# Graph attention layer on one core: fc_b brought in by a filling load, x added to it by a DMA from GpSimd's queue

## The chip, the core and the metric

The kernel runs on one core of a Trainium2 chip. TensorE (PE) multiplies matrices, VectorE (DVE), ScalarE (ACT) and GpSimd (POOL) work element by element, SyncE (SP) issues the DMAs of the kernel before. The time is the device time of one execution in microseconds; it was 1860.34 us in the median of 3 runs (1859.16 to 1862.06).

## The reference

8192 rows of 512 numbers, a 0/1 matrix `adj` of 8192 x 8192, and one layer:

```python
h = _layernorm(x, ln1_g, ln1_b)
Wh = h @ W                                   # 8192 x 64
e = f_src[:, None] + f_dst[None, :]          # f = Wh @ a, then leaky relu, slope 0.2
att = jax.nn.softmax(jnp.where(adj > 0, e, MASK_VAL), axis=1)
x = x + (att @ Wh) @ fc_w.T + fc_b
h2 = _layernorm(x, ln2_g, ln2_b)
m = jax.nn.gelu(h2 @ fc1_w.T + fc1_b, approximate=False)   # 1024 wide
return x + m @ fc2_w.T + fc2_b
```

The change concerns one term: `x + fc_b`, which must lie in a buffer before the attention's result is added to it.

## The kernel before, in words

After a first stage (layernorm, `Wh`, the factors of the softmax; about 130 us) the 8192 rows go in 16 blocks of 512. A block is a loop of 32 steps q. In a step, SP loads a tile of `adj` (512 KB, a ring of 4, line 325), DVE compares and masks it (`sign`, L705, two instructions; `mask_sign`, L717), ACT turns the signs into two masks (L524, L525), and PE multiplies the masks with the weights (L898, L899, L908). DVE writes the sign of step q+1 right behind the mask of step q.

Beside this the MLP of the rows of earlier blocks runs in halves of 16 steps c (256 rows, two tiles t of 128 rows; n counts the halves). The step at which each engine does a piece stands in tables at the top: PE does `fc` (L932, the attention's output projection) at c 5 and 9; DVE adds it to the rows and takes the statistics (`rows_and_stats`, L764 to L772) at `X2_AT` = 8 and 11; GpSimd takes the power -1/2 of the variance (L442) at the same steps; DVE normalises at 10 and 12; PE transposes, runs fc1 (L954) and fc2 (L970) for the eight slices h of the hidden width at `FC1_AT` and `FC2_AT`; ACT takes the GELU (L532, L534); GpSimd subtracts (`m_lo`, L447) at `SPLIT_AT` = 2, 4, 5, 5, 8, 12, 12, 12; DVE adds the MLP's result to the rows at c 15 (`finish_rows`, L790).

The rows live in two slots `x2[0]` and `x2[1]` (512 KB each). In each half one slot is turned over: SP stores it (L378, c 5, waits `y_made`), waits for the store to land (`out_done`), and loads the next x into it (L386, c 6). GpSimd then adds `fc_b`, held broadcast in `fcb_bc`, in two instructions (L437, c 6, waits `x_in`), and DVE's L764 waits for those by `xb_made`.

All engines take their instructions in the order written; a wait holds everything behind it on its engine. On GpSimd, in each half, the order is: `m_lo` of h 0 to 3, the two adds, L442 of tile 0, `m_lo` of h 4, L442 of tile 1, `m_lo` of h 5, 6, 7. On SP the load of the tile of step q waits until DVE has masked step q - 4.

Of the kernel before, what the change touches and what calls it, by code (L numbers as in the profile page):

```python
# [57 lines left out]
HI_AT = (11, 14)  # L58
LO_AT = (12, 15)
Y_AT = 15  # L60
STORE_AT = 5
LOAD_AT = 6
BIAS_AT = 6
HALF = NQ // NS
WT = NT // 4

# [5 lines left out]
BIAS3_AT = 16  # L72
STAGE2_AT = 21
FC2_PREP_AT = 22
FCB_AT = 30


def gat_layer(nc, x, adj_tiles, w, w_t, a, fc_wt, fc_b, ln1_g, ln1_b, ln2_g, ln2_b,
# [9 lines left out]
    with ctx:  # L88
# [6 lines left out]
        def sem(name):  # L95
            return ctx.enter_context(nc.semaphore(name))
# [61 lines left out]
        xn = part(38, 2)  # L158
        tmp = xn
        gl = part(40, 2).rearrange("p (r n) -> p r n", r=2)  # L160
        fcb_bc = part(42, 2)
        row3 = c_bc[0:3, :]
        tail3 = part(24, 1).bitcast(BF16)[0:3, :]
        bias3 = part(44, 1).bitcast(BF16)
# [41 lines left out]
        full0_made = sem("full0_made")  # L206
        full_made = sem("full_made")
        row3_in = sem("row3_in")
        fcb_in = sem("fcb_in")
        carrier = sem("carrier")  # L210
        consts_set = sem("consts_set")
        prep_chain = sem("prep_chain")
# [43 lines left out]
        den_read = sem("den_read")  # L256
        comb_made = sem("comb_made")
        comb_free = sem("comb_free")
        x_in = [sem("x_in0"), sem("x_in1")]
        xb_made = sem("xb_made")  # L260
        bias_chain = sem("bias_chain")
        bias3_made = sem("bias3_made")
        den_col = sem("den_col")
# [40 lines left out]
        def _(sp):  # L304
# [34 lines left out]
            def block_sp(ib, par, attn, steps):  # L339
                first = isinstance(ib, int) and ib == 0  # L340
                for q in range(NQ):
# [13 lines left out]
                    if first and q == ROW3_AT:  # L355
                        sp.wait_ge(sac_out, 48)
                        sp.dma_start(row3, fc2_b.broadcast_to([3, D])).then_inc(row3_in, 16)
                    if first and q == FCB_AT:
                        sp.wait_ge(stage2_read, 2)
                        sp.dma_start(fcb_bc, fc_b.broadcast_to([P, D])).then_inc(fcb_in, 16)  # L360
                    if attn and q == 3 * NQ // 4:
                        if first:
                            sp.wait_ge(bias3_made, 1)
# [11 lines left out]
                    if c == STORE_AT and has_store(ib, half):  # L375
# [2 lines left out]
                        sp.dma_start(out[bass.ds(ib - 2, 1), :, half * TS:(half + 1) * TS]  # L378
                                     .rearrange("g p t d -> (g p) t d"), x2[odd]
                                     ).then_inc(out_done[odd], 16)  # L380
                    if c == LOAD_AT and front:
                        if has_store(ib, half):

                            sp.wait_ge(out_done[odd], (ib - 1) * 16)
                            sp.sem_inc(carrier, 1)
                        sp.dma_start(x2[odd], x[bass.ds(ib - 1, 1), :, half * TS:(half + 1) * TS]  # L386
                                     .rearrange("g p t d -> (g p) t d")
                                     ).then_inc(x_in[odd], 16)

            blocks(sp, block_sp)  # L390
            for n in range(2 * NB - 2, 2 * NB):
# [8 lines left out]
        def _(pool):  # L400
# [24 lines left out]
            def block_pool(ib, par, attn, steps):  # L425
                for half in range(NS):
                    back, front = steps[half]
                    n = 2 * ib - 3 + half
                    odd = half % 2
                    for c in range(HALF):  # L430
                        if front and c == BIAS_AT:

                            if isinstance(ib, int) and ib == 1:
                                pool.wait_ge(fcb_in, 16)
                            pool.wait_ge(x_in[odd], ib * 16)
                            for t in range(TS):
                                pool.tensor_tensor(x2[odd][:, t, :], x2[odd][:, t, :], fcb_bc, ALU.add  # L437
                                                   ).then_inc(xb_made, 1)
                        for t in range(TS):
                            if front and c == X2_AT[t]:  # L440
                                pool.wait_ge(var2, n * TS + (TS + t + 1))
                                pool.tensor_tensor(rstd[:, t:t + 1], var_eps[:, t:t + 1],  # L442
                                                   minus_half[:, t:t + 1], ALU.pow).then_inc(rstd2, 1)
                        for h in range(HT):
                            if back and c == SPLIT_AT[h]:
                                pool.wait_ge(gelu_made, n * HT + (h + 3))
                                pool.tensor_tensor(m_lo[:, h % 2, :], gl[:, h % 2, :],  # L447
                                                   m_hi[:, h % 2, :].bitcast(F32), ALU.subtract
                                                   ).then_inc(m_made, 1)
# [98 lines left out]
        def _(dve):  # L548
# [172 lines left out]
            def epilogue(ib, q):  # L721
# [2 lines left out]
                e = ib * EPI_CHAIN  # L724
                if q == 0:
                    dve.wait_ge(attn_ps, ib + 1)
                    dve.wait_ge(ac_in, ib * 32 + 32)
                    dve.wait_ge(comb_free, ib + 1)
                    dve.tensor_tensor(comb, a_bc, ps_pos[:, :], ALU.mult).then_inc(epi_chain, 1)
                    dve.tensor_tensor(tmp, c_bc, ps_neg[:, :], ALU.mult).then_inc(epi_chain, 1)  # L730
                    dve.wait_ge(epi_chain, e + 1)
                    h = P // 2
                    dve.tensor_tensor(a_bc[0:h, :], a_bc[0:h, :], ps_den[0:h, :], ALU.mult).then_inc(den_parts, 1)
                    dve.tensor_tensor(a_bc[h:P, :], c_bc[h:P, :], ps_den[h:P, :], ALU.mult).then_inc(den_parts, 1)
# [20 lines left out]
                    dve.wait_ge(comb_made, ib + 1)  # L755
                    dve.sem_inc(ac_free, 1)

            def rows_and_stats(n, half, t):

                slot, tile = x2[half][:, t, :], TS * half + t  # L760
                c = n * (TS * MLP_CHAIN) + t * MLP_CHAIN
                dve.wait_ge(xb_made, n * TS + (t + 1))
                dve.wait_ge(fc_ps, n * TS + (t + 1))
                dve.scalar_tensor_tensor(out=slot, in0=ps_x[:, :], scalar=rden[:, tile:tile + 1], in1=slot,  # L764
                                         op0=ALU.mult, op1=ALU.add).then_inc(x2_made, 1)
# [26 lines left out]
            def block_dve(ib, par, attn, steps):  # L792
# [4 lines left out]
                for q in range(NQ):  # L797
# [13 lines left out]
                    for t in range(TS):  # L811
                        if front and c == LO_AT[t]:
                            low_half(n + 1, t)
                        if front and c == X2_AT[t]:
                            rows_and_stats(n + 1, half, t)
                        if front and c == XN_AT[t]:
                            normalise(n + 1, half, t)
                    if back and c == Y_AT:
# [220 lines left out]
```

## Time and profile before

| | |
|---|---|
| device time, median of 3 runs | 1860.34 us (1859.16 to 1862.06) |
| device time of the profiled execution | 1859.51 us |
| its span | 1857.7 us |
| PE busy | 1708.7 us, 92% |
| DVE busy | 1588.4 us, 86% |
| ACT busy | 1299.7 us, 70% |
| POOL busy | 474.1 us, 26% |
| granted TensorE clock, mean | 0.958 |
| bytes moved by DMA | 339.04 MB, mean 183 GB/s |
| GpSimd's adds of fc_b (L437) | 64 instructions, 115.5 us |

The device time is 1.8 us more than the span, which runs from the first to the last instruction of the profile. "Busy" counts an engine's own instructions, not its waits. In a row of the timeline the bracket at the end gives the idle time of the engine ahead of the instruction and what ended it; where there is none, the engine had been working.

### The profile page before, as it was taken

Reading aid. Unit: us, or ns where it says so; the run is one execution under the profiler, and the core shown is the slowest. Engines: PE = TensorE matmul, PEld = TensorE weight load, DVE = VectorE, ACT = ScalarE, POOL = GpSimd, SP = SyncE. Lnnn points to the kernel's source line nnn. Section 1 sums busy time; section 2 is a strip of 40 time slices with the busy share of each in tenths; the row PEclk is TensorE's granted clock in tenths of the full one; section 3 lists DMA queues with packets and bytes.
Section 4 is the critical chain, followed back from the end, with each engine's and each line's share of the span. In section 5 each row is a group of like instructions: output and inputs, shape, how many; then the busy total and the mean of one; then the engine's idle time right before and its main releaser. Section 6 shows DMA issues by size and latency. Waiting matters only on the chain.

```text
span 1857.7 us, 32686 instructions
## 1 busy us (share of the span) xinstructions
PE 1708.7 (92%) x10254; PEld 1252.4 (67%) x10286; DVE 1588.4 (86%) x2405; ACT 1299.7 (70%) x1733; POOL 474.1 (26%) x414
## 2 busy tenths in 40 slices
PE   6977779999989999899989998999989998999998
PEld 5874446666666767676667766776767666766777
DVE  7869899989889998989889898989889888989831
ACT  3547578777767777677778776786767776777732
POOL 1130112232222222222312232222222222223222
PEclk9976689999999999999999999999999999999999
DMA  5515556555645556565655555565656555555510
GB/s 201 204 47 207 206 199 210 185 208 190 208 168 179 194 190 218 171 221 181 211 174 191 191 191 186 193 217 175 210 172 221 176 181 186 181 209 192 188 47 23
DMA packets 96152, 339.04 MB, mean 183 GB/s; under 512 B 11747, under 2 KB 12067, under 8 KB 93926
## 3 DMA queue, kind: packets, MB, share of 16 engines
q1 hardware_dynamic: 95974, 336.82, 53.1%
q8 instruction: 93, 1.52, 0.3%
q14 instruction: 85, 0.70, 0.1%
HBM read 319.90 MB, written 16.88 MB: 181 GB/s over the span
## 4 chain that ended last, share of the span: by engine, by line
issue 61%; POOL 16%; PE 13%; DVE 6%; DMA 1%; ACT 1%; POOLq 0%; SPq 0%; ACTq 0%; DVEq 0%; PEldq 0%
POOL m_lo L447 10%; POOL arena L437 5%; PE bank L851 3%; PE bank L954 3%; PE bank L970 3%; DVE arena L717 2%; DVE arena L705 2%; PE bank L837 1%; PE bank L898 1%; PE bank L899 1%; POOL rstd L442 1%; DMA arena<-in_adj_tiles 1%; PE bank L908 1%; DMA arena<-in_fc_wt 1%; ACT mneg L525 0%
## 5 line engine op out<-in xcount | busy, mean ns | idle before, releaser
L524 ACT ACTIVATE mpos<-arena 128x1024 fp32r<-128x1024 bf16 x512 | 542.6, 1060 | 244.5 <-DVE arena L717 239.0
L717 DVE SCALAR_TENSOR_TENSOR arena<-arena 128x1024 bf16<-128x1024 int32 x512 | 678.5, 1325 | 34.4 <-DMA arena<-in_adj_tiles 5.7
L705 DVE TENSOR_SCALAR arena<-arena,negd 128x512 bf16<-128x512 f32 x1024 | 518.6, 548 | 55.0 <-ACT mneg L525 39.2
L525 ACT ACTIVATE mneg<-arena 128x1024 fp32r<-128x1024 bf16 x512 | 536.5, 1048 | 0.0
L898 PE MATMUL bank<-mpos,wpos 128*128 128x512 f32 x1024 | 454.6, 444 | 58.1 <-ACT mneg L525 38.3
L447 POOL TENSOR_TENSOR m_lo<-arena,m_hi 128x256 fp32r<-128x256 f32 x256 | 228.9, 899 | 861.3 <-ACT m_hi L534 861.3
L899 PE MATMUL bank<-mneg,wneg 128*128 128x512 f32 x1024 | 416.2, 406 | 0.0
L898 PEld LDWEIGHTS bank<-mpos,wpos 128*128 128x128 f32 x1024 | 201.3, 197 | 153.9 <-ACT mneg L525 79.7
L532 ACT ACTIVATE arena<-bank,fc_bias 128x256 f32<-128x256 f32 x256 | 119.6, 467 | 209.0 <-PE bank L954 160.2
L970 PE MATMUL bank<-fc_hi,m_hi 128*128 128x512 f32 x512 | 225.0, 439 | 23.1 <-POOL m_lo L447 22.5
L899 PEld LDWEIGHTS bank<-mneg,wneg 128*128 128x128 f32 x1024 | 202.1, 197 | 43.7 <-issue 12.5
L954 PE MATMUL bank<-h_hi,fc_hi 128*128 128x256 f32 x1024 | 177.1, 296 | 31.7 <-issue 26.8
L954 PEld LDWEIGHTS bank<-h_hi,fc_hi 128*128 128x128 f32 x1024 | 148.5, 194 | 82.5 <-issue 73.1
L970 PE MATMUL bank<-fc_hi,m_lo 128*128 128x512 f32 x512 | 203.0, 396 | 0.0
L970 PE MATMUL bank<-fc_lo,m_hi 128*128 128x512 f32 x512 | 202.7, 396 | 0.0
L970 PEld LDWEIGHTS bank<-fc_hi,m_hi 128*128 128x128 f32 x512 | 96.2, 188 | 117.2 <-POOL m_lo L447 55.9
L442 POOL TENSOR_TENSOR rstd<-var_eps,minus_half 128x1 f32<-128x1 f32 x64 | 98.0, 1532 | 300.9 <-DVE var_eps L772 300.9
L954 PE MATMUL bank<-h_hi,fc_lo 128*128 128x256 f32 x1024 | 167.3, 286 | 0.0
L954 PE MATMUL bank<-h_lo,fc_hi 128*128 128x256 f32 x1024 | 167.3, 286 | 0.0
L908 PE MATMUL bank<-mpos,den_pos 128*3 128x512 bf16 x1024 | 163.2, 398 | 0.0
L908 PE MATMUL bank<-mneg,den_neg 128*3 128x512 bf16 x1024 | 163.2, 398 | 0.0
L954 PEld LDWEIGHTS bank<-h_lo,fc_hi 128*128 128x128 f32 x1024 | 143.9, 195 | 0.0
(113 smaller groups left out, 1707.7 us busy)
## 6 DMA issues: line engine op xcount, KB each, us to landing
arena<-in_adj_tiles SPq DMA_DIRECT2D x512, 512.0 KB, 3.4
xin<-in_x SPq DMA_DIRECT2D x16, 1024.0 KB, 4.8
arena<-in_x SPq DMA_DIRECT2D x32, 512.0 KB, 4.5
out<-arena SPq DMA_DIRECT2D x32, 512.0 KB, 4.9
arena<-sac_dram SPq DMA_DIRECT2D x49, 256.0 KB, 7.0
arena<-in_fc_wt SPq DMA_DIRECT2D x2, 2048.0 KB, 9.9
fcw<-in_fc_wt SPq DMA_DIRECT2D x2, 128.0 KB, 3.2
arena<-in_fc_b SPq DMA_DIRECT2D x1, 256.0 KB, 4.4
```

The lines of the kernel that those rows point to most:

```text
L442: pool.tensor_tensor(rstd[:, t:t + 1], var_eps[:, t:t + 1], minus_half[:, t:t + 1], ALU.pow).then_inc(rstd2, 1)
L447: pool.tensor_tensor(m_lo[:, h % 2, :], gl[:, h % 2, :], m_hi[:, h % 2, :].bitcast(F32), ALU.subtract).then_inc(m_made, 1)
L524: act.activation(mpos[:, q % RM, :], src, ACT.Relu, scale=2.0).then_inc(masks, 1)
L525: act.activation(mneg[:, q % RM, :], src, ACT.Relu, scale=-2.0).then_inc(masks, 1)
L532: act.activation(gl[:, h % 2, :], ps_f[h % 2][:, 0:SUB], ACT.Gelu, bias=fc1_bias[:, h:h + 1])
L705: ins = dve.tensor_scalar(sign_ring[:, q % RS, u * BLK:(u + 1) * BLK], s_bc[:, par, :], negd[:, j:j + 1], 0.5, ALU.is_ge, ALU.subtract)
L717: dve.scalar_tensor_tensor(out=sign_ring[:, q % RS, :], in0=adj_ring[:, q % RA, :], scalar=0.0, in1=sign_ring[:, q % RS, :], op0=ALU.is_gt ...
L898: pe.matmul(ps_pos[:, :], wpos[:, j, :], mpos[:, r, cut], start=(j == 0), stop=(j == NT - 1))
L899: pe.matmul(ps_neg[:, :], wneg[:, j, :], mneg[:, r, cut], start=(j == 0), stop=(j == NT - 1))
L908: ins = pe.matmul(ps_den[o:o + 3, :], dw[:, j, :], half, start=(p == 0), stop=(p == NQ - 1), tile_position=(0, o))
L954: ins = pe.matmul(ps_f[h % 2][:, 0:SUB], wt[:, k, cut], v[:, k, :], start=(i == 0), stop=(i == 3 * KT - 1))
L970: ins = pe.matmul(ps_y[t][:, :], m[:, h % 2, cut], wt[:, h, :], start=False, stop=(h == HT - 1 and i == 2))
```

## The change

The slot is filled with `fc_b` in place of x: SP loads the one row of `fc_b`, broadcast to 128 partitions and both tiles (512 KB), at c 3. GpSimd's queue then issues a DMA that brings x and adds it to what lies in the slot, at c 6. DVE's L764 waits for the landing of that DMA. The store of the slot moves from c 5 to c 1. The two adds of GpSimd per half, `fcb_bc` with its load, and `xb_made` are gone. One wait for `stage2_read` moves to DVE and to SP's first filling load.

```diff
-STORE_AT = 5
-LOAD_AT = 6
-BIAS_AT = 6
+STORE_AT = 1
+PRESET_AT = 3
+ADD_AT = 6
...
-                    if c == LOAD_AT and front:
+                    if c == PRESET_AT and front:
+                        if isinstance(ib, int) and ib == 1:
+                            sp.wait_ge(stage2_read, 2)
                         if has_store(ib, half):
 
                             sp.wait_ge(out_done[odd], (ib - 1) * 16)
                             sp.sem_inc(carrier, 1)
-                        sp.dma_start(x2[odd], x[bass.ds(ib - 1, 1), :, half * TS:(half + 1) * TS]
-                                     .rearrange("g p t d -> (g p) t d")
-                                     ).then_inc(x_in[odd], 16)
+                        sp.dma_start(x2[odd], fc_b.unsqueeze(1).broadcast_to([P, TS, D])
+                                     ).then_inc(x_preset[odd], 16)
...
-                        if front and c == BIAS_AT:
-
-                            if isinstance(ib, int) and ib == 1:
-                                pool.wait_ge(fcb_in, 16)
-                            pool.wait_ge(x_in[odd], ib * 16)
-                            for t in range(TS):
-                                pool.tensor_tensor(x2[odd][:, t, :], x2[odd][:, t, :], fcb_bc, ALU.add
-                                                   ).then_inc(xb_made, 1)
+                        if front and c == ADD_AT:
+                            pool.wait_ge(x_preset[odd], ib * 16)
+                            pool.dma_start(x2[odd], x[bass.ds(ib - 1, 1), :, half * TS:(half + 1) * TS]
+                                           .rearrange("g p t d -> (g p) t d"), accum_op=ALU.add
+                                           ).then_inc(x_in[odd], 16)
...
                 if q == 0:
                     dve.wait_ge(attn_ps, ib + 1)
+                    if isinstance(ib, int) and ib == 0:
+                        dve.wait_ge(stage2_read, 2)
...
-                dve.wait_ge(xb_made, n * TS + (t + 1))
+                dve.wait_ge(x_in[half], ib * 16)
                 dve.wait_ge(fc_ps, n * TS + (t + 1))
```

On GpSimd, in a half of the block loop, around the turn from h 3 to h 4 (`m_lo` is the subtraction, `rstd` the power, `x_in0` the landing of x in slot 0), before:

```order
L447 TENSOR_TENSOR m_lo<-arena,m_hi 128x256 [waits gelu_made]
L435 REGISTER_ALU
L437 TENSOR_TENSOR arena<-arena 128x512 [waits x_in0]
L437 TENSOR_TENSOR arena<-arena 128x512
L441 ISA
L442 TENSOR_TENSOR rstd<-var_eps,minus_half 128x1 [waits var2]
L446 REGISTER_ALU
L447 TENSOR_TENSOR m_lo<-arena,m_hi 128x256 [waits gelu_made]
```

and of the change (`x_preset0` is the landing of fc_b in slot 0):

```order
L439 TENSOR_TENSOR m_lo<-arena,m_hi 128x256 [waits gelu_made]
L427 REGISTER_ALU
L428 ISA [waits x_preset0]
L428 DMA arena<-in_x 128x1024
L433 ISA
L434 TENSOR_TENSOR rstd<-var_eps,minus_half 128x1 [waits var2]
L438 REGISTER_ALU
L439 TENSOR_TENSOR m_lo<-arena,m_hi 128x256 [waits gelu_made]
```

The DMA stands where the adds stood: behind the `m_lo` of h 3. On SP, in the same half, the store and the load into the slot, before (`signed` counts DVE's masked tiles):

```order
L325 DMA arena<-in_adj_tiles 128x1024
L376 ISA
L378 ISA [waits y_made]
L378 DMA out<-arena 128x1024
L324 REGISTER_ALU
L325 ISA [waits signed]
L325 DMA arena<-in_adj_tiles 128x1024
L384 ISA
L386 ISA [waits out_done0]
L386 DMA arena<-in_x 128x1024
```

where that first load is the one of step 5; and of the change, where the first load is the one of step 1:

```order
L322 DMA arena<-in_adj_tiles 128x1024
L370 ISA
L372 ISA [waits y_made]
L372 DMA out<-arena 128x1024
L321 REGISTER_ALU
L322 ISA [waits signed]
L322 DMA arena<-in_adj_tiles 128x1024
L321 REGISTER_ALU
L322 ISA [waits signed]
L322 DMA arena<-in_adj_tiles 128x1024
L380 ISA
L382 DMA arena<-in_fc_b 128x2x512 [waits out_done0]
```

The store stood behind the load of step 5 and stands behind that of step 1; two loads of `adj` lie between it and the filling load, one lay there before.

## Rows read from the trace of the kernel before

**Rows 1.** The page: the span, and each engine's busy time.

```profile
span 1857.7 us, 32686 instructions
PE 1708.7 (92%) x10254; PEld 1252.4 (67%) x10286; DVE 1588.4 (86%) x2405; ACT 1299.7 (70%) x1733; POOL 474.1 (26%) x414
```

**Rows 2.** PE's waits, 360 to 1760 us: total us, times, longest.

```profile
PE bank L970 <- POOL m_lo L447: 21.3, 14, 1.9
```

**Rows 3.** Timeline of GpSimd: start us, duration us, engine, line, operation.

```profile
975.05 3.71 POOL L437 TENSOR_TENSOR arena<-arena 128x512 f32<-128x512 f32 x2
...
1022.34 3.70 POOL L437 TENSOR_TENSOR arena<-arena 128x512 f32<-128x512 f32 x2
...
1039.59 1.71 POOL L447 TENSOR_TENSOR m_lo<-arena,m_hi 128x256 fp32r<-128x256 f32 x2
...
1075.63 3.71 POOL L437 TENSOR_TENSOR arena<-arena 128x512 f32<-128x512 f32 x2
...
1090.81 1.61 POOL L442 TENSOR_TENSOR rstd<-var_eps,minus_half 128x1 f32<-128x1 f32 x1 [6.25 <-DVE var_eps L772]
```

**Rows 4.** Timeline of DVE around the same adds.

```profile
978.96 0.74 DVE L764 SCALAR_TENSOR_TENSOR arena<-bank,rden,arena 128x512 f32<-128x512 f32 x1
...
1023.50 2.83 DVE L705 TENSOR_SCALAR arena<-arena,negd 128x512 bf16<-128x512 f32 x2
1026.25 0.74 DVE L764 SCALAR_TENSOR_TENSOR arena<-bank,rden,arena 128x512 f32<-128x512 f32 x1
...
1030.71 0.88 DVE L705 TENSOR_SCALAR arena<-arena,negd 128x512 bf16<-128x512 f32 x2 [1.22 <-ACT mneg L525]
...
1079.94 0.74 DVE L764 SCALAR_TENSOR_TENSOR arena<-bank,rden,arena 128x512 f32<-128x512 f32 x1
...
1088.74 0.74 DVE L764 SCALAR_TENSOR_TENSOR arena<-bank,rden,arena 128x512 f32<-128x512 f32 x1
```

**Rows 5.** Timeline of PE: the fc2 product that needs `m_lo` of h 5.

```profile
992.68 0.50 PE L970 MATMUL bank<-fc_hi,m_hi 128*128 128x512 f32 x1 [1.03 <-POOL m_lo L447]
...
1040.65 0.50 PE L970 MATMUL bank<-fc_hi,m_hi 128*128 128x512 f32 x1
...
1093.42 0.50 PE L970 MATMUL bank<-fc_hi,m_hi 128*128 128x512 f32 x1 [1.91 <-POOL m_lo L447]
```

**Rows 6.** DMA issues: tensor, queue, times, KB each, median us to landing.

```profile
arena<-in_adj_tiles SPq DMA_DIRECT2D x512, 512.0 KB, 3.4
xin<-in_x SPq DMA_DIRECT2D x16, 1024.0 KB, 4.8
arena<-in_x SPq DMA_DIRECT2D x32, 512.0 KB, 4.5
out<-arena SPq DMA_DIRECT2D x32, 512.0 KB, 4.9
arena<-sac_dram SPq DMA_DIRECT2D x49, 256.0 KB, 7.0
```

**Rows 7.** Busy time by stretch; the last two columns are DMA share and GB/s.

```profile
1024.00:1026.00 2.00, 2.00 (x10) 1.64 (x10) 2.00 (x2) 0.00 (x0) 2.00 (x2) 1.00 1.07 424
```

**Rows 8.** Timelines of DVE, SP, ACT and PE in the first steps of a half.

```profile
1001.90 1.29 DVE L790 TENSOR_TENSOR arena<-bank,arena 128x512 f32<-128x512 f32 x2 [1.13 <-PEq L975]
...
1012.90 1.22 DVE L717 SCALAR_TENSOR_TENSOR arena<-arena 128x1024 bf16<-128x1024 int32 x1
...
1007.22 0.35 SPq L378 DMA_DIRECT2D out<-arena  x1
...
1015.13 1.04 ACT L525 ACTIVATE mneg<-arena 128x1024 fp32r<-128x1024 bf16 x1
...
1019.21 0.39 PE L898 MATMUL bank<-mpos,wpos 128*128 128x512 f32 x1
```

**Rows 9.** Timeline of DVE at the end, where no masks are made.

```profile
1785.99 0.75 DVE L764 SCALAR_TENSOR_TENSOR arena<-bank,rden,arena 128x512 f32<-128x512 f32 x1 [2.93 <-POOL arena L437]
...
1792.27 0.75 DVE L764 SCALAR_TENSOR_TENSOR arena<-bank,rden,arena 128x512 f32<-128x512 f32 x1 [3.06 <-PE bank L932]
```

More of the change, by code:

```diff
@@ L74 @@
 FC2_PREP_AT = 22
-FCB_AT = 30
 def gat_layer(nc, x, adj_tiles, w, w_t, a, fc_wt, fc_b, ln1_g, ln1_b, ln2_g, ln2_b,
@@ L160, in gat_layer @@
         gl = part(40, 2).rearrange("p (r n) -> p r n", r=2)
-        fcb_bc = part(42, 2)
         row3 = c_bc[0:3, :]
@@ L208, in gat_layer @@
         row3_in = sem("row3_in")
-        fcb_in = sem("fcb_in")
         carrier = sem("carrier")
@@ L258, in gat_layer @@
         comb_free = sem("comb_free")
+        x_preset = [sem("x_preset0"), sem("x_preset1")]
         x_in = [sem("x_in0"), sem("x_in1")]
-        xb_made = sem("xb_made")
         bias_chain = sem("bias_chain")
@@ L357, in block_sp @@
                         sp.dma_start(row3, fc2_b.broadcast_to([3, D])).then_inc(row3_in, 16)
-                    if first and q == FCB_AT:
-                        sp.wait_ge(stage2_read, 2)
-                        sp.dma_start(fcb_bc, fc_b.broadcast_to([P, D])).then_inc(fcb_in, 16)
                     if attn and q == 3 * NQ // 4:
@@ L756, in epilogue, with rows_and_stats @@
                     dve.sem_inc(ac_free, 1)
-            def rows_and_stats(n, half, t):
+            def rows_and_stats(ib, n, half, t):
                 slot, tile = x2[half][:, t, :], TS * half + t
                 c = n * (TS * MLP_CHAIN) + t * MLP_CHAIN
-                dve.wait_ge(xb_made, n * TS + (t + 1))
+                dve.wait_ge(x_in[half], ib * 16)
                 dve.wait_ge(fc_ps, n * TS + (t + 1))
@@ L814, in block_dve @@
                         if front and c == X2_AT[t]:
-                            rows_and_stats(n + 1, half, t)
+                            rows_and_stats(ib, n + 1, half, t)
                         if front and c == XN_AT[t]:
```

## The prediction, made before the changed kernel was run

> **What bounds the kernel now.** I read the page first. PE is busy 92% and DVE 86% of 1857.7 us [rows 1], so both are near the bound and the shares don't say which one a change must free. PE's waits in the block loop do: its one large, regular wait is for GpSimd's `m_lo`, 21.3 us in 14 times [rows 2]. I followed it through the timelines. It falls in the first half of each block, at the fc2 product of h 5: 1.91 us idle at 1093.42 and 1.03 us at 992.68 [rows 5]; 8 times of the first kind and 6 of the second make the 21.3. What is late there is DVE, not GpSimd: the `m_lo` of h 5 stands behind L442 of tile 1, which had idled 6.25 us for DVE's variance [rows 3]. And DVE has no gap from its L764 of tile 0 (1079.94) to that of tile 1 (1088.74) [rows 4], so the start of L764 of tile 0 sets the end of PE's wait. Any delay or gain there passes to PE one for one, a gain only until the 1.91 or 1.03 us are used up.
>
> What set the start of that L764? GpSimd's two adds run from 1075.63 to 1079.34 and from 975.05 to 978.76 [rows 3]; L764 starts at 1079.94 and 978.96 [rows 4], that is 4.3 and 3.9 us after the first add starts. DVE names no wait for them, since it was held inside its own L705: the pair beside the adds took 2.83 us where the pair at 1030.71 took 0.88 [rows 4]. DVE would be ready about 1.95 us sooner without the adds.
>
> In the second half of a block PE does not wait at this product: it starts at 1040.65 without idle time [rows 5], 0.2 us after the first of the two `m_lo` from 1039.59 (0.86 us each) is done [rows 3]. DVE had 1.22 us idle on the way, waiting for ACT [rows 4]. Here a delay of L764 is free up to 1.4 us.
>
> **The change part by part.** The adds go. That frees 3.7 us of GpSimd and 1.95 us of DVE per half, but not for PE: in the adds' place stands a DMA, issued at the same moment (behind `m_lo` of h 3), and DVE's L764 of tile 0 now waits for its landing. Let L be the time from where the first add started to that landing. Behind the waiting L764 on DVE stand the statistics, the mask of step 9, the normalising and everything else; for the variance waits GpSimd, with `m_lo` of h 4 and 5 behind it, and for these PE. DVE's saved 1.95 us turn into waiting once L exceeds about 2.3 us. So per half the cost is:
>
> - first half, 8 of them: L - 4.3;
> - first half, 6 of them: L - 3.9;
> - second half, 15 of them: L - 3.9 - 1.4 = L - 5.3, if positive.
>
> The first such half of the program has no MLP beside it, so neither GpSimd nor PE is held by it: nothing.
>
> L is what the trace of before doesn't show: no DMA comes from GpSimd, none adds. The lower bound is the plain 512 KB load at 3.4 us [rows 6]. The upper one is the x load and the store behind each other, 4.5 + 4.9 = 9.4 us [rows 6], since the adding DMA must read the slot as well as x, and write it. The nearest row is the 1024 KB load, which reads as many bytes as this one does from both sides: 4.8 us [rows 6]. To it I add 1.2 us, an estimate for the software's work at the issue and for sharing the engines with the `adj` loads, of the size by which x (4.5) exceeds an `adj` tile of the same size (3.4). That gives L = 6.0 in a first half. In a second half they stand at 1.07 [rows 7], full, behind the three broadcasts, which take 7.0 us in the median [rows 6]; I take L = 7.0 there.
>
> The sum: 8 x (6.0 - 4.3) = 13.6; 6 x (6.0 - 3.9) = 12.6; 15 x (7.0 - 5.3) = 25.5.
>
> The two halves at the end have no masks, and DVE waits for GpSimd's first add openly, 2.93 us at 1785.99 [rows 9]. That add took 1.3 us, the DMA takes about 5 in empty queues: 3.7 us later, of which the 3.06 us that DVE idles before its next L764 [rows 9] hide most. With what leaks, 1 us each, 2 in all.
>
> A page of the notes speaks against my L. What the rows show is that plain loads from SP land after 3.4 to 4.8 us [rows 6]. The Trainium skill (DMA: Bandwidth & Descriptors, Anatomy of one DMA) puts a DMA from GpSimd at 2.0 us plus its bytes over 436 GB/s, which is 3.2 us for 512 KB. By that the first halves would gain 8 x 1.1 + 6 x 0.7 = 13 us, the second halves would cost nothing, and the kernel would be faster. [...]
>
> Another page goes the other way. L705 was stretched from 0.88 to 2.83 us beside the adds [rows 4], so DVE and GpSimd do exclude each other here. The Trainium skill (SBUF — State Buffer, SBUF: two separate sides) says that while DVE runs an instruction on both ports GpSimd can't write the descriptors of its DMA. A pair of L705, 0.88 us, may then stand ahead of L: 29 halves x 0.88 = 26 us more at most.
>
> The store moves from step 5 to step 1. SP then waits for `finish_rows`, which ends at 1003.19 (1001.90 + 1.29), and the store goes at about 1003.4 instead of 1007.22 [rows 8]. Behind this wait stand the `adj` loads of steps 2 and 3, behind the wait for the store's landing (4.9 us [rows 6], so 1008.4) the filling load and the loads of steps 4 and 5. In a second half the load of step 4 is issued at about 1008.9, right behind 512 KB of `fc_b`. With the 6 us that a load queued so takes (an estimate from 4.8 for 1 MB plus the same 1.2) it lands at 1014.9; DVE wants it at 1012.90. DVE is 2 us late from there on. PE is not: its product of step 4 starts at 1019.21, the masks were there at 1016.17 (1015.13 + 1.04) [rows 8], 3.0 us of cover. And L764 is late by more on account of L, so the 2 us add nothing. In a first half DVE does the epilogue in these steps and its tiles are far ahead: nothing. If the cover goes, it costs what is beyond 3 us, 15 times.
>
> The filling load lands at about 1014, GpSimd asks for it at 1022: hidden. One load of `fc_b` goes, the waits for `stage2_read` are long met: nothing. 32 x 512 KB more are moved, 5% of the 339 MB, and land in stretches already counted.
>
> Total: 13.6 + 12.6 + 25.5 + 2 = 54 us. On the profiled execution's 1859.5 us (span 1857.7) that is 1913.2; the median of the runs is 0.8 above it, so 1914 us.
>
> **The rivals.** *The DMA lands before the adds would have ended.* Then L is under 3.9 and DVE gets part of its 1.95 us back. For it: 3.4 us for an `adj` tile. Against it: the x loads of this size have a median of 4.5 [rows 6], and this DMA does more. At L = 3.4: 8 x -0.9 + 6 x -0.5 = -10 us, 1850 us; 12%. The whole of PE's wait, 21 us, is the end of what can be gained.
>
> *L about 4.2 to 4.5*, as if x came in by SP: 8 x 0.1 + 6 x 0.5 and nothing in second halves, +4 us or less, 1862 us; 10%.
>
> *The adding is slow*: L of 8.5 to 9.4 because reading the slot and adding go one behind the other. For it: the bounds of the rows; against it: nothing in the trace. At 9.0: 8 x 4.7 + 6 x 5.1 + 15 x 3.7 + 5 = 129 us, 1989 us; 15%.
>
> *The early loads of a second half bind.* Store, two tiles, fc_b and two tiles follow within some 6 us, 3 MB, and a tile comes over 3 us late. At 1.5 us beyond the cover, 15 times, and L as forecast: the delay of DVE up to L764 is shared with it, so about +15 us on the forecast, 1929 us; 13%.
>
> **How the numbers follow.** Forecast 50% (L 5 to 8, 1880 to 1955), rivals 12, 10, 15 and 13%. Range: from the faster case, of which half is let in, 1856, to 1985, which is L of about 8.8 to 9. Within 0.2%, about what a measurement of this kernel can tell from no change, are 1857 to 1864. Faster 12%, same 10%, slower 78%.
>
> **What the profile after would show.** GpSimd's queue with 32 issues and their landing: about 6 us, 5 or less in the last two. DVE's L764 with a wait for that DMA in nearly all halves, L less the 2.3 us, so 3 to 5 us each, some 110 us in all. PE's wait for `m_lo` at the h 5 product grown from 1.9 and 1.0 to about 3.6 and 3.1 and new in second halves, part of it perhaps already at the masks of step 9. L705 at 0.88 us a pair everywhere. SP waiting at the store for L790 in every half, DVE waiting for `adj` tiles at step 4 of second halves. The prediction fails if the landing is under 4.3 us, or if PE turns out to wait for masks early in the second half.

## The result, and the profile after

The changed kernel takes 2011.83 us in the median of 4 runs (1997.74 to 2023.08), against 1859.75 us of the kernel before in the same comparison: a ratio of 1.0816, with a 95% interval of 1.0744 to 1.0889. It is 8% slower. The forecast was 1914 us with a range of 1856 to 1985: the sign was right, the cost of 54 us was a third of the measured 152.

The page of the changed kernel: span, busy time of the engines, five groups of instructions (busy us, mean ns of one, idle before and what ended most of it), the GpSimd queue's packets, MB and share, and four DMA rows (times, KB, median us to landing).

```profile
span 2021.4 us, 32626 instructions
PE 1756.8 (87%) x10254; PEld 1277.7 (63%) x10286; DVE 1534.4 (76%) x2405; ACT 1301.5 (64%) x1733; POOL 381.8 (19%) x382
...
q0 software_dynamic: 4608, 16.78, 5.0%
...
L709 DVE SCALAR_TENSOR_TENSOR arena<-arena 128x1024 bf16<-128x1024 int32 x512 | 672.6, 1314 | 75.8 <-DMA arena<-in_adj_tiles 51.8
L892 PE MATMUL bank<-mpos,wpos 128*128 128x512 f32 x1024 | 458.2, 447 | 147.1 <-ACT mneg L517 125.7
...
L964 PE MATMUL bank<-fc_hi,m_hi 128*128 128x512 f32 x512 | 233.8, 457 | 23.6 <-POOL m_lo L439 23.4
...
L948 PE MATMUL bank<-h_hi,fc_hi 128*128 128x256 f32 x1024 | 179.1, 298 | 47.7 <-issue 43.0
...
L758 DVE SCALAR_TENSOR_TENSOR arena<-bank,rden,arena 128x512 f32<-128x512 f32 x64 | 47.7, 745 | 196.2 <-DMA arena<-in_x 196.2
...
arena<-in_adj_tiles SPq DMA_DIRECT2D x512, 512.0 KB, 4.4
...
arena<-in_fc_b SPq DMA_DIRECT2D x32, 512.0 KB, 6.5
arena<-in_x POOLq DMA_DIRECT2D x32, 512.0 KB, 8.0
out<-arena SPq DMA_DIRECT2D x32, 512.0 KB, 3.5
```

The lines of the changed kernel have moved: L764 of before is L758, L705 is L697, L717 is L709, L898 is L892, L954 is L948, L970 is L964, L447 is L439, and GpSimd's adds at L437 are the DMA at L428. DVE is busy 54 us less than in [rows 1], since L705 no longer stretches beside the adds. In their place DVE stands 196.2 us at L758 for x. PE did not come to wait for `m_lo` (23.4 us at L964; 22.5 before) but for the masks: 125.7 us at L892, 38.3 before. "Issue" at L948 is time in which PE waited for nothing that the profile shows. The page of before has these rows.

```profile
L898 PE MATMUL bank<-mpos,wpos 128*128 128x512 f32 x1024 | 454.6, 444 | 58.1 <-ACT mneg L525 38.3
...
L970 PE MATMUL bank<-fc_hi,m_hi 128*128 128x512 f32 x512 | 225.0, 439 | 23.1 <-POOL m_lo L447 22.5
...
L954 PE MATMUL bank<-h_hi,fc_hi 128*128 128x256 f32 x1024 | 177.1, 296 | 31.7 <-issue 26.8
```

One second half of the changed kernel, in the timelines (start us, duration us, engine, line, operation, and in brackets the idle time ahead and what ended it). DVE, then GpSimd, then PE:

```profile
1080.58 1.29 DVE L784 TENSOR_TENSOR arena<-bank,arena 128x512 f32<-128x512 f32 x2 [1.54 <-PEq L969]
...
1088.30 1.23 DVE L709 SCALAR_TENSOR_TENSOR arena<-arena 128x1024 bf16<-128x1024 int32 x1 [2.35 <-DMA arena<-in_adj_tiles]
...
1111.93 0.75 DVE L758 SCALAR_TENSOR_TENSOR arena<-bank,rden,arena 128x512 f32<-128x512 f32 x1 [6.37 <-DMA arena<-in_x]
...
1134.61 1.29 DVE L784 TENSOR_TENSOR arena<-bank,arena 128x512 f32<-128x512 f32 x2 [1.42 <-PEq L969]
...
1102.83 0.75 POOL L439 TENSOR_TENSOR m_lo<-arena,m_hi 128x256 fp32r<-128x256 f32 x1 [1.88 <-ACT m_hi L526]
1103.51 0.89 POOL L428 DMA_DIRECT2D arena<-in_x  x1
...
1112.73 1.12 PE L926 MATMUL bank<-fcw,arena 128*128 128x512 f32 x2 [0.54 <-DVE arena L758]
1117.26 0.50 PE L892 MATMUL bank<-mpos,wpos 128*128 128x512 f32 x1 [3.41 <-ACT mneg L517]
...
1125.42 0.50 PE L964 MATMUL bank<-fc_hi,m_hi 128*128 128x512 f32 x1 [0.52 <-POOL m_lo L439]
```

The half begins at 1081.87, when both `finish_rows` are done (1080.58 + 1.29). GpSimd issues the DMA 21.6 us into it; before, the first add started 19.2 us into the half that began at 1003.19 (1022.34, [rows 3]). L758 follows 8.4 us behind the issue, where L764 followed 3.9 us behind the first add. The mask of step 9 stands behind L758 on DVE and reaches PE through ACT, which is the wait of 3.41 us. The half lasts 54.0 us (1134.61 - 1080.58); before, each second half lasts 47.9.

The same reckoning was made for 28 halves of each kernel, from the starts of L784 and L758 (L790 and L764) in DVE's timeline and of GpSimd's add or DMA. There are three kinds: first halves at the turn of the loop (6, where PE's L948 waits for "issue"), the other first halves (8), and second halves (14). For each kernel, as means against the same halves of before: how much later the add or DMA is issued, the time from there to the start of L758 (L, 3.9 to 4.3 before), how much later L758 starts, and how much longer the half lasts.

```
                    first, at the turn       other first halves       second halves
                    issue  L    L758  half   issue  L    L758  half   issue  L    L758  half
changed kernel       3.3   8.0   7.2   7.4   -0.4   7.0   2.4   2.0    2.3   8.7   7.1   6.4
store 5, fill 6      0.1   7.0   3.0   3.2   -0.4   6.7   2.1   1.9    0.2   9.0   5.3   5.2
store 3, fill 4     -0.2   7.8   3.6   3.5   -0.4   6.9   2.3   1.8    0.0   8.9   5.0   4.6
x without adding     2.9   5.3   4.1   4.5   -0.4   5.8   1.1   1.0    2.4   7.2   5.7   5.6
before, store early  3.4   3.9   3.2   3.4    0.0   4.3   0.0  -0.4    0.9   3.9   1.0   0.3
store 3, 4, add 5     -     -   -1.8  -0.2     -     -   -2.3  -2.6     -     -   -1.8   0.1
```

The last two kernels of the table are the kernel before with store and load at steps 1 and 3, and the changed kernel with the steps 3, 4 and 5 (its DMA is issued at another place, so the first two columns are left empty). In all rows where L758 comes later, a first half is longer by its delay within 0.5 us, and a second half by its delay less 0.1 to 0.8 us. So the one quantity to explain in a slower kernel is when L758 starts. A gain does not pass on so: where L758 comes earlier, in the last row, only the other first halves get shorter. For the changed kernel the halves add up to 44.4 + 16.2 + 88.9 = 149.5 us; 7.6 us come in ahead of them and 6.5 in the last two halves, together the 163.7 by which the span has grown.

### The profile page after: what moved, and what is told of

Its sections match the earlier page's. It is cut to its first block, busy times and chain, and to the rows that moved or that the text cites. A ratio compares the mean times of both kernels' runs of the same rounds, so it can differ in the third digit from the quotient of the medians.

```text
span 2021.4 us, 32626 instructions
## 1 busy us (share of the span) xinstructions
PE 1756.8 (87%) x10254; PEld 1277.7 (63%) x10286; DVE 1534.4 (76%) x2405; ACT 1301.5 (64%) x1733; POOL 381.8 (19%) x382
## 4 chain that ended last, share of the span: by engine, by line
issue 69%; POOL 10%; PE 9%; DVE 6%; DMA 3%; ACT 2%; POOLq 1%; SPq 0%; ACTq 0%; DVEq 0%; PEldq 0%
POOL m_lo L439 9%; PE bank L845 3%; DVE arena L709 2%; DMA arena<-in_x 1%; DVE arena L697 1%; PE bank L948 1%; PE bank L964 1%; PE bank L831 1%; POOL arena L428 1%; ACT mneg L517 1%; DMA arena<-in_adj_tiles 1%; DMA arena<-in_fc_wt 0%; PE bank L892 0%; POOL rstd L434 0%; POOLq L438 0%
## 5 line engine op out<-in xcount | busy, mean ns | idle before, releaser
L709 DVE SCALAR_TENSOR_TENSOR arena<-arena 128x1024 bf16<-128x1024 int32 x512 | 672.6, 1314 | 75.8 <-DMA arena<-in_adj_tiles 51.8
L892 PE MATMUL bank<-mpos,wpos 128*128 128x512 f32 x1024 | 458.2, 447 | 147.1 <-ACT mneg L517 125.7
L697 DVE TENSOR_SCALAR arena<-arena,negd 128x512 bf16<-128x512 f32 x1024 | 467.2, 498 | 41.4 <-ACT mneg L517 26.1
L893 PE MATMUL bank<-mneg,wneg 128*128 128x512 f32 x1024 | 423.4, 413 | 0.0
L439 POOL TENSOR_TENSOR m_lo<-arena,m_hi 128x256 fp32r<-128x256 f32 x256 | 222.9, 875 | 922.9 <-ACT m_hi L526 922.9
L892 PEld LDWEIGHTS bank<-mpos,wpos 128*128 128x128 f32 x1024 | 204.1, 199 | 252.6 <-ACT mneg L517 190.7
L964 PE MATMUL bank<-fc_hi,m_hi 128*128 128x512 f32 x512 | 233.8, 457 | 23.6 <-POOL m_lo L439 23.4
L948 PE MATMUL bank<-h_hi,fc_hi 128*128 128x256 f32 x1024 | 179.1, 298 | 47.7 <-issue 43.0
L948 PEld LDWEIGHTS bank<-h_hi,fc_hi 128*128 128x128 f32 x1024 | 151.8, 198 | 99.0 <-issue 89.0
L964 PE MATMUL bank<-fc_lo,m_hi 128*128 128x512 f32 x512 | 208.4, 407 | 0.0
L964 PE MATMUL bank<-fc_hi,m_lo 128*128 128x512 f32 x512 | 208.2, 407 | 0.0
L758 DVE SCALAR_TENSOR_TENSOR arena<-bank,rden,arena 128x512 f32<-128x512 f32 x64 | 47.7, 745 | 196.2 <-DMA arena<-in_x 196.2
L964 PEld LDWEIGHTS bank<-fc_hi,m_hi 128*128 128x128 f32 x512 | 100.6, 196 | 120.5 <-issue 55.5
L902 PE MATMUL bank<-mpos,den_pos 128*3 128x512 bf16 x1024 | 171.2, 415 | 0.0
L902 PE MATMUL bank<-mneg,den_neg 128*3 128x512 bf16 x1024 | 171.2, 415 | 0.0
L948 PE MATMUL bank<-h_hi,fc_lo 128*128 128x256 f32 x1024 | 168.8, 288 | 0.0
L948 PE MATMUL bank<-h_lo,fc_hi 128*128 128x256 f32 x1024 | 168.0, 287 | 0.0
```

The costliest lines, as they stand in the source:

```text
L439: pool.tensor_tensor(m_lo[:, h % 2, :], gl[:, h % 2, :], m_hi[:, h % 2, :].bitcast(F32), ALU.subtract).then_inc(m_made, 1)
L697: ins = dve.tensor_scalar(sign_ring[:, q % RS, u * BLK:(u + 1) * BLK], s_bc[:, par, :], negd[:, j:j + 1], 0.5, ALU.is_ge, ALU.subtract)
L709: dve.scalar_tensor_tensor(out=sign_ring[:, q % RS, :], in0=adj_ring[:, q % RA, :], scalar=0.0, in1=sign_ring[:, q % RS, :], op0=ALU.is_gt ...
L892: pe.matmul(ps_pos[:, :], wpos[:, j, :], mpos[:, r, cut], start=(j == 0), stop=(j == NT - 1))
L893: pe.matmul(ps_neg[:, :], wneg[:, j, :], mneg[:, r, cut], start=(j == 0), stop=(j == NT - 1))
L902: ins = pe.matmul(ps_den[o:o + 3, :], dw[:, j, :], half, start=(p == 0), stop=(p == NQ - 1), tile_position=(0, o))
```

## The experiments

Each ratio is against the kernel before in the same comparison. Its median was 1858.18 us beside four of the runs (store early, store late, DMA without adding, add at step 5), 1861.56 us beside two (store at 3 and filling load at 4 with the add at 6; the store moved alone), and 1863.09 us beside the other four.

**The early store and load alone.** The kernel before, with its adds, and the two numbers of the store and load as in the change.

```diff
-STORE_AT = 5
-LOAD_AT = 6
+STORE_AT = 1
+LOAD_AT = 3
```

> The kernel before with nothing changed but its steps: store at 1, load of x at 3, GpSimd's two adds stay. Theory A (the landing of GpSimd's DMA behind DVE's L758 is the cost, the early store is cheap since PE has about 3 us of cover at step 4): 1860 to 1868 us. Theory B (the early store and the loads behind it starve DVE of adj tiles, and that is the half of the 152 us that the landing can't pay): 1895 to 1935 us. The wait of DVE for adj tiles, 51.8 us in the changed kernel and 5.7 before, should stay under either.

Measured: 1878.56 us (1872.68 to 1882.86), ratio 1.0112 [1.0068, 1.0156]. From its page:

```profile
L717 DVE SCALAR_TENSOR_TENSOR arena<-arena 128x1024 bf16<-128x1024 int32 x512 | 675.2, 1319 | 60.0 <-DMA arena<-in_adj_tiles 33.1
...
L954 PE MATMUL bank<-h_hi,fc_hi 128*128 128x256 f32 x1024 | 178.4, 298 | 49.1 <-issue 44.4
```

The prediction had this at nothing; it costs 20 us (against 1858.18), more than the first theory's range and less than the second's. Nearly all sits in the six first halves at the loop's turn (20.5 us in the profile): there PE, with its inputs ready, waits for "issue" 44.4 us in place of 26.8. The late `adj` tiles cost 0.3 us a second half, since L764 is late by only 0.9. In the changed kernel the issue is late by 2.3 us there; the difference goes with the filling load in x's place at step 3, which takes 6.5 us to land (x here 5.1), but no run takes it apart from the rest.

**The adding DMA without the early store.**

```diff
-STORE_AT = 1
-PRESET_AT = 3
+STORE_AT = 5
+PRESET_AT = 6
```

> The changed kernel with the store at step 5 and the filling load at step 6, where the kernel before has store and load; the adding DMA stays at 6 on GpSimd. Theory A: the filling load still lands ahead of GpSimd's turn (about 6.5 us after its issue), so 1990 to 2012 us. Theory B: 1925 to 1965 us, with DVE's waits for adj tiles back under 15 us.

Measured: 1974.29 us (1967.96 to 1981.15), ratio 1.0634 [1.0585, 1.0684]. This lies between the ranges of the two theories. Most of the loss is there without the early store: L is 9.0 us in second halves, and a half pays for it nearly in full.

**The store between the two.** To see whether it is the place of the store or the filling load ahead of the DMA that counts.

```diff
-STORE_AT = 1
-PRESET_AT = 3
+STORE_AT = 3
+PRESET_AT = 4
```

> The changed kernel with the store at step 3 and the filling load at step 4, the adding DMA still at step 6. Theory: what the early store adds beyond the landing is a later issue of GpSimd's DMA in second halves (2 us) and the stall of instruction fetch at the loop's turn (43 us against 27). With the store at step 3 both should go as they went with the DMA at step 5 (27.2 us, issue 19.2 us into a second half), so only the landing of 8 to 8.5 us is left: 1965 to 1980 us, as with the store at step 5 (1974). Rival: the filling load in the queues ahead of the adding DMA is what makes it slow; it then lands sooner, at 6 to 7 us, and the time is 1925 to 1950 us. Rival: every earlier store costs by itself: 1990 us or more.

Measured: 1962.13 us (1956.83 to 1982.49), ratio 1.0572 [1.0497, 1.0648], just under the first theory's 1965. From its page:

```profile
L948 PE MATMUL bank<-h_hi,fc_hi 128*128 128x256 f32 x1024 | 178.3, 297 | 30.0 <-issue 25.4
...
arena<-in_adj_tiles SPq DMA_DIRECT2D x512, 512.0 KB, 3.4
arena<-in_fc_b SPq DMA_DIRECT2D x32, 512.0 KB, 6.1
arena<-in_x POOLq DMA_DIRECT2D x32, 512.0 KB, 8.2
```

The issue is back at its place, PE's wait at the turn too, and the `adj` tiles land in 3.4 us again. The landing of 8.2 us has not moved. So about 101 us of the change (1962.13 against 1861.56) are this landing behind an issue at step 6, and about 50 us more are the store at step 1 and the filling load at step 3. The filling load just ahead of the DMA isn't what makes it slow: with two steps between them the landing takes as long (8.3 us with the filling load in the same step, above).

**The same DMA without adding.** x comes by GpSimd's queue at the same place and overwrites the slot, so that `fc_b` is left out of the sum.

```diff
-                                           .rearrange("g p t d -> (g p) t d"), accum_op=ALU.add
+                                           .rearrange("g p t d -> (g p) t d")
```

> The changed kernel with GpSimd's DMA as a plain load of x; it overwrites the slot, so fc_b is left out of the sum. It tells what of the 8.0 us to landing is the adding. If the adding (reading the slot as well) is the larger part: landing about 5.5 us, and the time falls to 1885 to 1910 us. If it is GpSimd's issue and the full queues: landing 7 to 8 us and 1970 to 2010 us.

Measured: 1979.74 us (1966.86 to 1980.68), ratio 1.0644 [1.0591, 1.0697].

```profile
L758 DVE SCALAR_TENSOR_TENSOR arena<-bank,rden,arena 128x512 f32<-128x512 f32 x64 | 47.7, 746 | 142.9 <-DMA arena<-in_x 142.9
...
arena<-in_x POOLq DMA_DIRECT2D x32, 512.0 KB, 5.8
```

The adding costs 2.2 us of landing in the median (8.0 against 5.8) and 32 us of the time. The landing is as the first expectation had it, the time as the second: 142.9 of the 196.2 us of wait at L758 remain without the adding. A plain load by GpSimd's queue would already have lost: with the landing gone down to 5.8, the issue is still 2.4 us late in second halves.

**The add one step earlier.**

```diff
-ADD_AT = 6
+ADD_AT = 5
```

> The changed kernel with the adding DMA at step 5 on GpSimd, ahead of m_lo of h 2 instead of behind m_lo of h 3, about 6 us earlier. Theory A: it lands before DVE reaches its L758, DVE keeps the 1.95 us that the adds cost it, and PE's wait for m_lo in first halves shrinks: 1840 to 1870 us, the clock nearly as before. Theory B: the early loads stay, 1900 to 1940 us. If GpSimd now waits for the filling load (it lands about 1 us after GpSimd could issue in second halves), m_lo of h 2 is late by that and 5 to 15 us are lost.

Measured: 1855.88 us (1849.41 to 1871.22, 10 runs), ratio 0.998 [0.9943, 1.0018]: no change against before, and 156 us less than the changed kernel. A step later on GpSimd's queue meant more than a step in time. At step 6 the issue stands behind the `m_lo` of h 3; at step 5 it stands ahead of that of h 2, and comes 10 to 15 us sooner into the half, by the means of the three kinds. The wait at L758 is gone but for 13.7 us in one half. What is left of the early store shows in PE's "issue" at the turn, 43.1 us, and the halves at the turn, 14 us longer in all, eat up most of the 20 us that the other first halves gain.

**Store 4, fill 5, add 5.** 

> The changed kernel with store at 4, filling load at 5, adding DMA at 5. Theory C (with the adding DMA at 5 the landing is off DVE's path, and what is left of the cost, against the gain, is the early store: adj tiles late by 1.7 us at step 4 and the instruction fetch at the loop's turn, 43 us in 6 waits where the kernel before has 27): PE's wait for issue at L948 back to 24 to 28 us, DVE's waits for adj tiles under 20 us, 1833 to 1848 us. Rival D (the landing is again late, since the filling load lands only about 16 us into the half): DVE waits 1 to 3 us at L758 in second halves and the time is 1855 to 1880 us.

Measured: 1854.19 us (1847.83 to 1863.2, 12 runs), ratio 0.9954 [0.9929, 0.9979]. Here the filling load lands later, and the DMA with it: L758 is 2.0 us late in second halves and these last 1.5 us longer (20 us over 14). The time lies just under the rival's range, and the rival's 2 us are there. The mean granted clock (0.963) and PE's "issue" at L948 (24.9 us) are close to those of the next kernel (0.969 and 27.2 us), whose other halves are as long, so the 17 us between the two come from this small delay of L758.

**Store 3, fill 4, add 5.** 

> As the last one, a step earlier: store at 3, filling load at 4, adding DMA at 5. The store goes out at the same moment as at step 1, when the rows are finished, but the adj tiles of steps 2 and 3 are ahead of it. If the instruction fetch at the loop's turn collides with the store itself: PE's wait for issue at L948 is 40 us or more and 1848 to 1862 us. If it collides with the tiles bunched behind the store: back under 30 us and 1833 to 1848 us.

Measured: 1837.39 us (1833.81 to 1838.15), ratio 0.9855 [0.9809, 0.9902]. This is faster than both kernels. Its page, and GpSimd's and DVE's timelines of a second half that begins at 1088.77:

```profile
span 1835.2 us, 32658 instructions
...
L964 PE MATMUL bank<-fc_hi,m_hi 128*128 128x512 f32 x512 | 223.1, 436 | 14.3 <-POOL m_lo L439 13.4
...
L948 PE MATMUL bank<-h_hi,fc_hi 128*128 128x256 f32 x1024 | 176.7, 296 | 31.9 <-issue 27.2
...
arena<-in_x POOLq DMA_DIRECT2D x32, 512.0 KB, 7.7
...
1099.16 1.02 POOL L428 DMA_DIRECT2D arena<-in_x  x1 [2.81 <-DMA arena<-in_fc_b]
1104.60 0.73 POOL L439 TENSOR_TENSOR m_lo<-arena,m_hi 128x256 fp32r<-128x256 f32 x1 [4.42 <-ACT m_hi L526]
...
1109.86 0.74 DVE L758 SCALAR_TENSOR_TENSOR arena<-bank,rden,arena 128x512 f32<-128x512 f32 x1
```

The DMA takes 7.7 us, hardly less than in the changed kernel, and L758 does not wait for it: it is issued 10.4 us into the half, 10.7 us ahead of L758, which starts without idle time. GpSimd waits 2.81 us for the filling load, and the `m_lo` behind it still idles 4.42 us for ACT, so that wait is covered too.

**The adds taken out, and the store moved alone.** Whether the gain of this kernel, 26 us against 1863.09, is the adds' or comes from the store's place. `fc_b` is left out of the sum.

```diff
                             for t in range(TS):
-                                pool.tensor_tensor(x2[odd][:, t, :], x2[odd][:, t, :], fcb_bc, ALU.add
-                                                   ).then_inc(xb_made, 1)
+                            pool.sem_inc(xb_made, TS)
```

> The kernel before without GpSimd's two adds (fc_b is left out of the sum; the wait for x stays). It shows what their going is worth by itself. By the prediction's reading (DVE 1.95 us sooner in each half, PE's wait for m_lo in first halves used up, nothing in second halves): 21 us less, 1836 to 1842 us, PE's wait for m_lo from 21 us to under 5. If the adds hold nobody: within 4 us of 1859.

Measured: 1837.67 us (1834.76 to 1838.5), ratio 0.9856 [0.981, 0.9902]. The other one is the kernel before with `STORE_AT = 3` and `LOAD_AT = 4`:

> The kernel before, its adds by GpSimd kept, with the store at step 3 and the load of x at step 4. Theory: what the variant with steps 3, 4 and 5 gains (1837 us) is the adds' disappearance from DVE's path, as leaving them out gave (1838 us); moving the store alone gives nothing: 1858 to 1864 us. Rival: the adds also run earlier for an earlier landing of x, or the transfers meet less traffic, so that the place of the store is a part of the gain: 1840 to 1855 us. Rival: the store at step 3 costs adj tiles, which the gain of the adds then covers: 1865 to 1875 us.

Measured: 1862.39 us (1855.27 to 1870.69, 10 runs), ratio 1.0009 [0.9986, 1.0032]. So the gain is the adds' alone, and the variant with steps 3, 4 and 5 takes the whole of it. The size came as expected, the wait did not: PE's wait for `m_lo` in the block loop fell from 21.3 us only to 11.6, not under 5.

**PE kept busy where its clock fell.** After the wait at 1117.26 the clock is low for some us. Windows of the changed kernel: from:to and us, busy (instructions) of PE, PEld, DVE, ACT and POOL, granted clock, DMA share, GB/s.

```profile
1112.00:1117.00 5.00, 1.32 (x3) 0.30 (x2) 4.73 (x8) 1.79 (x2) 2.53 (x2) 1.00 0.15 29
1117.00:1121.00 4.00, 3.74 (x15) 1.91 (x16) 4.00 (x8) 3.55 (x6) 0.00 (x0) 0.60 0.64 225
1121.00:1125.00 4.00, 3.90 (x25) 3.17 (x23) 3.74 (x8) 2.98 (x6) 2.19 (x2) 0.98 0.41 131
```

PE worked 1.32 of 5 us, and in the next 4 us the granted clock was 0.60, most of the time at the lower of its levels, 1.2 GHz. The mean clock of the run fell from 0.958 to 0.933, so the clock was a suspect for the loss that the landing didn't seem to explain. The test puts ten products into PE's wait ahead of step 9; the attention's sums are changed by them.

```diff
+                    if front and back and attn and c == 9:
+                        for i in range(10):
+                            pe.matmul(ps_pos[:, :], wpos[:, PAIR * (q - 1), :], mpos[:, (q - 1) % RM, 0:BLK],
+                                      start=False, stop=False)
```

> The changed kernel with ten more products on PE ahead of the attention's products of step 9 in each half of the block loop (the product of step 8 once more, 10 x 0.23 us; the attention's sums are changed by it). PE is idle there for 2 to 4 us. Theory E (a gap of PE costs again as much because the granted clock falls to half for 3.4 us behind it, 43 low stretches where the kernel before has 19): fewer low stretches, 30 or less, and 1975 to 2000 us, faster though PE does more. Rival: the clock costs nothing since DVE and ACT are late anyway: 2008 to 2030 us.

Measured: 2008.28 us (1999.45 to 2027.84), ratio 1.076 [1.0705, 1.0816], with a mean clock of 0.957. From its page:

```profile
L892 PE MATMUL bank<-mpos,wpos 128*128 128x512 f32 x1024 | 450.0, 439 | 75.4 <-ACT mneg L517 52.1
...
L964 PE MATMUL bank<-fc_hi,m_hi 128*128 128x512 f32 x512 | 226.8, 443 | 57.1 <-POOL m_lo L439 56.9
```

The clock is back and the time isn't. What PE no longer spends on slow products it now waits for `m_lo`: 56.9 us against 23.4. The end of that wait is set by DVE's L758, as before. The clock fell in all 14 second halves of the changed kernel and in 3 of this one, which are 6.7 us longer than before, against 6.4. The low clock filled time in which PE would have waited anyway; a cost of its own does not show there, though the runs of each kernel spread over some 25 us. This theory fell.

## Why the prediction was wrong

The forecast was too low by 98 us (1914 against 2011.83). Two of its steps carry most of this: it let the delay by the early loads vanish behind the landing, where the two add, and it sized the landing L at 6 and 7 us, where 7 to 8.7 came. A stall of PE at the turn of the loop was no term at all.

**What bounds the kernel: right for a delay, not for a gain.** L764 of tile 0 sets the end, and any delay passes on. In first halves it did so one for one (7.2 us gave 7.4, 2.4 gave 2.0). The 21 us that it set as the end of what can be gained came out in size, 21.2 us of the profiled span without the adds and 25 us of the medians (1837.67 against 1863.09; the interval of the ratio, 0.981 to 0.9902, is 18 to 35 us), but not by its mechanism. The eight other first halves got 2.3 us shorter each, more than the 1.91 us of PE's wait, which shrank only by half; those at the turn, with 1.03 us of wait, got no shorter. That the sum agrees is in part luck.

**The step that failed first: "early loads add nothing".** The prediction worked out that DVE would be 2 us late from step 4 of second halves on, and it was (2.35 us idle at 1088.30). It then dropped these 2 us, because L would dominate. But L counts from the issue, and the issue is late as well: it stands behind the `m_lo` of h 3, that behind ACT's GELU of h 3, and ACT takes this after the masks of the steps before, which follow DVE. The two delays come one behind the other and add. Measured 2.3 us in the mean of 14 second halves, 35 us over the 15. At the turn of the loop the stall of PE grew too, by 16.2 us in 6 halves, and the issue came 3.3 us later there, 20 us; for this the prediction had no term, though PE's largest "issue" waits, 26.8 us in 6 times, were on the page it read.

**The size of L.** Taken as 6.0 in first halves and 7.0 in second; measured 7.0 and 8.0 in the two kinds of first half, and 8.7. That is 8 + 12 + 26 = 46 us more by the prediction's own sum. The nearest row was ill chosen. The 1024 KB load has as many bytes as an adding DMA reads, but it is a plain load from SP. The plain load by GpSimd took 5.8 us, the adding another 2.2; the upper end of the bounds, 9.4, was nearer to the 8.7 of second halves than the 7.0 taken.

**The 1.4 us of cover in second halves.** At most half of it was there: a second half grew by the delay of L764 less 0.1 to 0.8 us, in the five kernels of the table in which it came later. That DVE idled 1.22 us for ACT [rows 4] was probably no slack, since ACT's next masks follow DVE's and are late with it; no run isolates this. Some 0.7 us in 15 halves, 10 us.

**The tail.** 2 us forecast, 6.5 measured: from the issue of the last two DMAs to L758 it took 6.8 and 5.6 us, not 5. Together 35 + 20 + 46 + 10 + 4 = 115 us, less 3 for an issue 0.4 us earlier in eight first halves, beside the 110 by which the growth of the span (164) passed the forecast's 54.

**The rivals.** The slow adding (L of 8.5 to 9.4) was right in second halves on L, and at L of 9.0 throughout it gave 1989 us; it lacked the later issue like the rest. The rival in which early loads bind named the right place, but priced it at 15 us as shared with L, where it adds. Faster or equal was excluded at this place of the issue, and reached by moving it one step: the prediction took the issue's place as given and never asked how early it could be.

**The signs.** DVE's waits for the DMA came to 196 us and not 110. The landing was 8.0 us and not 6, above 5 in the last two halves as well. PE's wait fell at the masks of step 9, which the text named only as a part. L705 kept to about 0.88 a pair (mean 498 ns, 548 before). DVE waited for `adj` in second halves as said (2.35 us at 1088.30), and SP waited at the store for it (L784) in all 30 halves with a store. Neither of the two signs by which the prediction would fail appeared: the landing was above 4.3 us, and in the early steps of second halves PE waited 1.4 us for masks in all.

**The rules weighed.** The median adding DMA took 8.0 us and the plain one from the same queue 5.8. The Trainium skill (DMA: Bandwidth & Descriptors, Anatomy of one DMA) gives 2.0 us and the bytes over 436 GB/s, by which 3.2 us is the estimate for 512 KB. The traces don't agree, and the measurement decides: 5.8 and 8.0 us beside the `adj` traffic, and still 5.6 us for the last adding DMA, where no masks are made. As to the Trainium skill (SBUF — State Buffer, SBUF: two separate sides) and DVE keeping GpSimd from writing descriptors: the 32 issues took 0.87 to 1.09 us on GpSimd, none stretched as L705 had been by the adds; no run here separates it from the rest of the landing, so that the 26 us which the prediction set for it at most stay open.

## What to carry to other kernels

When work of a few microseconds is replaced by a DMA, ask first how early the DMA can be issued, and what stands ahead of it in its queue: 7.7 us of landing kept nobody waiting with the issue at step 5, and with store and fill at the same steps the issue at step 6 made the kernel 125 us slower (1962.13 against 1837.39). Price a delay by adding what makes the issue late to what makes the landing late; a delay "covered by a larger one" is covered only if both run side by side, not if one starts the other. And time an adding DMA from a compute engine's queue by one of its own kind, not by a plain load.

## What the runs showed of the hardware

- A DMA of 512 KB from GpSimd's queue that adds in the slot took 8.0 us from issue to landing in the median (5.6 to 9.5), the same DMA without adding 5.8, an x load of the same size from SP 4.5 [rows 6]. Its issue holds GpSimd 0.89 us.
- Filling 512 KB from one broadcast row of `fc_b` took 6.5 us, longer than an `adj` tile of the same size (3.4 before, 4.4 in the changed kernel; 6.1 against 3.4 with the steps 3, 4 and 6).
- PE's stall at the turn of the loop depends on the traffic around it: 4.37 us at one turn before and 7.67 us at one of the changed kernel, 26.8 and 43.0 us over six turns. The rows, of the kernel before and then of the changed one:

```profile
953.32 1.22 PE L954 MATMUL bank<-h_hi,fc_hi 128*128 128x256 f32 x4 [4.37 <-issue]
```

```profile
1027.43 1.22 PE L948 MATMUL bank<-h_hi,fc_hi 128*128 128x256 f32 x4 [7.67 <-issue]
```

It was 42.0 to 44.4 us in the four other kernels with the store at step 1, and 24 to 29 in all with the store at step 3 or later, those with the add at step 6 among them. What the DMA engines did during these two stalls, in the same order:

```profile
948.95:953.32 4.37, 0.00 (x1) 0.01 (x1) 3.48 (x7) 1.26 (x2) 0.00 (x0) 0.97 0.10 24
```

```profile
1019.76:1027.43 7.67, 0.00 (x1) 0.00 (x1) 7.11 (x12) 2.00 (x2) 0.00 (x0) 0.66 0.88 293
```

They were busy 0.10 of the time in the one and 0.88 in the other. In the same way all six stalls of the kernel before, 4.0 to 5.6 us, met a DMA share of 0.02 to 0.34, and all six of the changed kernel, 5.9 to 8.8 us, one of 0.82 to 1.00. That it is the load of instructions held up behind the tiles is inferred from this, from one packet on each of the profile's two instruction queues within either stall, and from its place, in every second block where the loop turns; no run took it apart.
- In the changed kernel a low granted clock behind PE's waits (0.60 over 4 us) went with the loss and did not make it: with the mean clock back from 0.933 to 0.957 the time was the same within the spread of the runs. In the kernel before it did cost. All eight other first halves there have the wait of 1.9 us at L970, but only in five the granted clock fell behind it; these last 54.0 to 54.4 us, the three others 52.7 to 52.8. One of either kind, in which PE ran the same number of instructions, 295:

```profile
433.79:488.09 54.30, 51.03 (x295) 35.93 (x296) 49.17 (x74) 38.35 (x50) 15.34 (x12) 0.97 0.53 178
639.84:692.61 52.77, 49.52 (x295) 35.33 (x296) 49.58 (x74) 38.44 (x50) 14.35 (x12) 1.00 0.55 182
```

Without the adds the wait is half as long, the clock falls in none of the eight, and they last 51.1 to 51.5 us. This is a part of what the going of the adds gains, and the prediction had no term for it.
